# Rebuilding the first stage of a language-model tower: frames in pairs, one set of statistics for two norms, loads from two queues

## The edit

Two frames share the 128 partitions of one matmul: 17 matmuls with a block-diagonal Fourier matrix of 132 columns instead of 34 with 66, and 6 PSUM banks of 3 pairs, each handed on as it is done. The squares put frequencies 0 to 16 on partitions 0 to 63 and 16 to 32 on partitions 64 to 127, so that the projection contracts over 17 steps of 128 rows instead of 33 of 64. The second norm takes no statistics: for a variance v, norm(norm(x)) is (x - mean) / sqrt(v (1 + eps) + eps^2), made straight from the embedding in PSUM. The residual x + norm(x) becomes one multiply-add per tile with a gain and a shift, on ACT for three of the groups. One-hot words stay in one tile for all groups, interpolation weights are read in place, and the embedding of a group takes two PSUM banks instead of four. The first u uses four banks instead of two, and the projection x goes block by block as u is ready. The loads are issued from SP and ACT, with finer semaphores. `dtu` of the first pair is made on DVE instead of POOL.

```diff
-FR_BANK = BANK // (2 * FREQ)
-FR_BANKS = -(-NFR // FR_BANK)
+
+FPAIRS = NFR // 2
+FR_BANK = BANK // (4 * FREQ)
+FR_BANKS = -(-FPAIRS // FR_BANK)
+
+FHALF = FREQ // 2 + 1
...
+        def embed_bank(i):
+            return 2 * (i % 2)
+
+        def embed_tile(i, p):
+
+            return psum[:, embed_bank(i) + p // 2, (p % 2) * DM:(p % 2 + 1) * DM]
+
+        FIRST_U = (bank[6], bank[7], bank[4], bank[5])
...
+            def load(dst, src, signal):
+                sp.dma_start(dst, src).then_inc(signal, 16)
...
+            load(frame_ids[:, :], g("frame_ids"), frames_loaded)
+            load(dft[:, :], g("dft"), frames_loaded)
+            load(ids[:, :], g("ids").to_broadcast([VOCAB, TOK]), words_loaded)
+            load(vocab_col[:, :], g("vocab_col"), words_loaded)
+            load(table[:, :], g("table"), words_loaded)
...
+            load(ident[:, :], g("ident"), norm_loaded)
...
+            load(conv_bc[:, 0, :, :].rearrange("p t n -> p (t n)"), g("f_conv_w").to_broadcast([P, TAPS * DI]), fold_f_loaded)
...
-            def apply_second(i):
-
-                need(pool, transposed, i - 1)
-                pool.wait_ge(rstd_ready, 2 * i + 2)
...
+            pool.wait_ge(u_loaded, 16 * U_LOADS)
+            pool.wait_ge(fold_f_loaded, 16)
             fold_early_taps(0)
...
+            pool.wait_ge(fold_b_loaded, 16 * FOLD_B_LOADS)
+            fold_early_taps(1)
...
             fold_last_tap(0)
-            apply_second(1)
+            pool.wait_ge(a_exp, 1)
+            pool.tensor_scalar(a_neg[:, :, :, :], a_neg[:, :, :, :], -1.0, None, ALU.mult).then_inc(a_ready, 1)
...
-            make_dtu(0, 0)
-            apply_second(2)
             pool.wait_ge(fold_ready, 2)
...
+            for j in range(FR_BANKS):
+                pe.wait_ge(frame_ready, j + 2)
+                pairs = range(FR_BANK * j, min(FR_BANK * (j + 1), FPAIRS))
+                for f in pairs:
+                    at_ = 4 * FREQ * (f - FR_BANK * j)
+                    mm = pe.matmul(bank[j][0:VOCAB, at_:at_ + 4 * FREQ], frame_hot[:, f, :], dft_win[:, :],
+                                   start=True, stop=True)
+                mm.then_inc(spectrum_ready, 1)
...
+            def embed_frames(i, p):
+                t = GRP * i + p
+                pe.matmul(embed_tile(i, p)[:, EMB:DM], interp[:, t * P:(t + 1) * P], enc[:, :], start=True,
+                          stop=True).then_inc(embedded, 1)
...
+            pe.wait_ge(words_loaded, 16 * WORD_LOADS)
+            pe.wait_ge(squared, 1)
+            embed_words(0, 0)
+            embed_words(0, 1)
+            pe.wait_ge(mag_ready, FR_BANKS)
+            pe.wait_ge(proj_loaded, 16)
+            for f in range(FHALF):
+                mm = pe.matmul(bank[6][0:NFR, 0:ENC], mag[:, :, f], proj_w[:, f, :],
+                               start=(f == 0), stop=(f == FHALF - 1))
             mm.then_inc(enc_ready, 1)
+            embed_words(0, 2)
+            pe.wait_ge(interp_loaded, 16 * INTERP_LOADS)
             pe.wait_ge(enc_copied, 1)
-
-            def embed(i):
-                pe.wait_ge(hot_ready, i + 1)
-                pe.wait_ge(interp_ready, i + 1)
-                need(pe, embed_used, i)
-                for p in range(GRP):
-                    pe.matmul(bank[p][:, 0:EMB], group_hot[:, p, :], table[:, :], start=True, stop=True)
-                    mm = pe.matmul(bank[p][:, EMB:DM], interp_group[:, p, :], enc[:, :], start=True, stop=True)
-                mm.then_inc(embedded, 1)
+            embed_frames(0, 0)
+            embed_frames(0, 1)
+            embed_words(0, 3)
+            embed_frames(0, 2)
+            embed_frames(0, 3)
...
-            embed(0)
-            embed(1)
+            embed(1, (0, 1))
+            pe.wait_ge(norm_loaded, 16 * NORM_LOADS)
             transpose_group(0, bank[4:6])
-            pe.wait_ge(fold_loaded, 16 * FOLD_LOADS)
+            embed(1, (2, 3))
+            pe.wait_ge(u_loaded, 16 * U_LOADS)
             pe.wait_ge(norm_copied, 1)
-            project_first_u(0, SIDE_A)
-            project_first_u(1, SIDE_B)
-            pe.wait_ge(u_convolved, 1)
-            project_first_u(2, SIDE_A)
-            pe.wait_ge(u_convolved, 2)
-            project_first_u(3, SIDE_B)
-            embed(2)
+            pe.wait_ge(second_half_copied, 1)
+            for m in range(MI):
+                project_first_u(m, FIRST_U[m])
+            pe.wait_ge(dt_loaded, 16 * DT_LOADS)
+            project_x(0, (0,))
+            pe.wait_ge(banks23_used, 1)
+            transpose_group(1, bank[2:4])
+            pe.wait_ge(banks01_used, 1)
+            embed(2, range(GRP))
+            project_x(0, (1,))
+            project_x(0, (2,))
+            project_x(0, (3,))
+            project_dt(0, 0)
+            pe.wait_ge(u_convolved, MI)
+            transpose_group(2, bank[4:6])
+            embed(3, range(GRP))
+            project_dt(0, 1)
             pe.wait_ge(mamba_loaded, 16 * MAMBA_LOADS)
-            project_x(0)
-            project_dt(0, 0)
-            transpose_group(1, bank[4:6])
-            embed(3)
-            project_dt(0, 1)
-            transpose_group(2, bank[4:6])
-            pe.wait_ge(embed_used, GROUPS)
+            pe.wait_ge(banks01_used, 2)
...
+            act.dma_start(vocab_row[:, :], g("vocab_row")).then_inc(frames_loaded, 16)
+            act.dma_start(window[:, :], g("window")).then_inc(frames_loaded, 16)
+            act.dma_start(proj_w[:, :, :], g("proj_w").rearrange("p (f e) -> p f e", e=ENC)).then_inc(proj_loaded, 16)
+            act.dma_start(fold_w[:, 0, :, TAPS - 1, :], g("f_in_w").rearrange("(k p) n -> p k n", p=P)[:, :, 0:DI]
+                          ).then_inc(u_loaded, 16)
+            act.preload_act_table_set("sqrt_and_others")
...
+            def square(j):
+
+                at_ = bank_frames(j)
+                n = at_.stop - at_.start
+                s_ = bank[j][0:VOCAB, 0:n * 2 * FREQ].rearrange("p (f c k) -> p f c k", c=2, k=FREQ)
+                act.wait_ge(spectrum_ready, j + 1)
+                act.activation(squares[0:VOCAB, at_, :].rearrange("p f (c k) -> p f c k", c=2), s_[:, :, :, 0:FHALF],
+                               ACT.Square)
+                act.activation(squares[VOCAB:P, at_, :].rearrange("p f (c k) -> p f c k", c=2),
+                               s_[:, :, :, FREQ - FHALF:FREQ], ACT.Square).then_inc(squared, 1)
+
+            def root(j):
+                act.wait_ge(power_ready, j + 1)
+                act.activation(mag[:, bank_frames(j), :], mag[:, bank_frames(j), :], ACT.Sqrt).then_inc(mag_ready, 1)
+
+            square(0)
+            for j in range(1, FR_BANKS):
+                square(j)
+                root(j - 1)
+            root(FR_BANKS - 1)
...
+            def deviation(i):
+
+
+                act.wait_ge(norm_step, NORM_STEPS * (i + 1))
+                act.activation(std[:, i, 1, :], meanvar[:, i, :, 1], ACT.Sqrt, scale=1.0 + EPS, bias=eps[:, 1:2])
+                act.activation(std[:, i, 0, :], meanvar[:, i, :, 1], ACT.Sqrt, bias=eps[:, 0:1]).then_inc(std_ready, 1)
+
+            def add_norm(i, tiles, banks_used=None):
+
+                act.wait_ge(coef_ready, i + 1)
+                for p in tiles:
+                    r_ = resid[:, GRP * i + p, :]
+                    ins = act.activation(r_, r_ if i == GROUPS - 1 else embed_tile(i, p), ACT.Identity,
+                                         scale=gain[:, i, p:p + 1], bias=shift[:, i, p:p + 1])
+                if banks_used is not None:
+                    ins.then_inc(banks_used, 1)
+
...
+            def copy_first_half():
...
+                act.wait_ge(half_transposed, 1)
+                for k in range(KD):
+                    ins = act.activation(normT[:, k, PAD:PAD + 2 * P].rearrange("p (t n) -> p t n", t=2),
+                                         bank[4].rearrange("p (t k n) -> p k t n", t=2, k=KD)[:, k],
+                                         ACT.Identity, scale=affine[:, 0, k:k + 1], bias=affine[:, 1, k:k + 1])
+                ins.then_inc(norm_copied, 1)
...
+            act.wait_ge(eps_ready, 2)
             deviation(0)
+            act.wait_ge(norm_loaded, 16 * NORM_LOADS)
+            copy_first_half()
             deviation(1)
-            deviation(2)
...
-            cut_interp(2)
+            add_norm(0, range(GRP), banks01_used)
+            act.wait_ge(u_loaded, 16 * U_LOADS)
+            tap_first_u(0, FIRST_U[0])
+            act.preload_act_table_set("silu_and_others")
+            add_norm(1, (0, 1))
+            tap_first_u(1, FIRST_U[1])
             silu_first_u(0)
-            tap_first_u(2, SIDE_A)
+            add_norm(1, (2, 3), banks23_used)
...
             silu_first_u(3)
-            deviation(3)
+            act.preload_act_table_set("sqrt_and_others")
             act.wait_ge(low_cleared, 1)
             copy_low(0)
-            deviation(4)
+            deviation(2)
             exp_tables()
+            act.wait_ge(dt_loaded, 16 * DT_LOADS)
```

(194 more changed lines are left out.)

173 lines of the change are left out of this document (71 added, 102 removed).

## What the kernel has to compute

```python
# layer 0: embedding + magnitude of a short Fourier transform, per word of the vocabulary
word = emb_table[ids]                                   # 179 columns
sig = one_hot(ids, 64) -> (2*64, 1024)
frames = reflect_pad(sig)[:, 64*t + n] * window         # 17 frames of 64 per sequence
mag = |rfft(frames)|                                    # 33 frequencies
up = linear_interp(mag, 17 -> 1024)
x = concat(word, up @ proj_w.T + proj_b)                # proj: (64 words * 33 freq) -> 77 columns
# residual and mixer input
x = x + norm(x)                                         # norm: layer norm without scale and shift
h = norm(norm(x)) * gamma + beta                        # x here is the embedding
# then: two-direction mamba (state 16, 512 channels) on h, added to x;
# a linear layer with a low-rank term, causal attention with rope, and an fp8 MLP, each with its residual
```

## Baseline

| | before |
|---|---|
| median of the runs | 1239.99 us (1239.7 to 1241.4) |
| profiled execution: time / span | 1239.09 / 1237.3 us |
| mean granted TensorE clock | 0.877 |
| PE busy | 1012.0 us (82%) |
| DVE busy | 995.2 us (80%) |
| POOL busy | 904.4 us (73%) |
| ACT busy | 638.6 us (52%) |
| first scan of chunk 0 starts | 91.28 us |

### Its profile

The page is one execution under the profiler, slowest core; times in us unless marked ns, Lnnn a source line. Parts: engine busy times, 40 slices in busy tenths (PEclk is TensorE's granted clock), DMA queues, the critical chain, the costliest instruction groups (busy, mean ns, idle before and its releaser), DMA issues.

```text
span 1237.3 us, 13347 instructions
## 1 busy us (share of the span) xinstructions
PE 1012.0 (82%) x4502; PEld 685.5 (55%) x4502; DVE 995.2 (80%) x1137; ACT 638.6 (52%) x1033; POOL 904.4 (73%) x426
## 2 busy tenths in 40 slices
PE   6566996898699779959976997798675588989998
PEld 6334554755565565547545646655463574666554
DVE  1767899989989999999899899989999976454231
ACT  2357576456556654764675466557643421323332
POOL 2358989998988999899699989988999933111000
PEclk9966988897799789888977997898686699999999
DMA  8013444444434454444344544444485300000011
GB/s 238 0 60 130 147 136 165 141 155 150 158 136 143 149 171 153 153 138 164 117 164 153 167 145 141 153 163 139 144 274 199 122 1 1 1 1 1 1 34 34
DMA packets 85631, 149.73 MB, mean 121 GB/s; under 512 B 11873, under 2 KB 17719, under 8 KB 85145
## 3 DMA queue, kind: packets, MB, share of 16 engines
q1 hardware_dynamic: 85180, 148.37, 36.3%
q10 hardware_dynamic: 384, 0.52, 0.1%
HBM read 146.24 MB, written 2.62 MB: 120 GB/s over the span
## 4 chain that ended last, share of the span: by engine, by line
PE 48%; DVE 20%; issue 9%; ACT 7%; DMA 4%; POOL 3%; SPq 1%; POOLq 0%; DVEq 0%; ACTq 0%
PE psum L636 16%; DVE psum L1381 11%; PE psum L703 10%; PE psum L967 4%; PE psum L679 4%; DVE state L1388 4%; DVE state L1381 3%; DMA b_bc<-bc_scratch 3%; PE psum L893 3%; PE psum L869 2%; ACT psum L1078 2%; PE psum L942 2%; PE psum L856 2%; POOL state L527 1%; PE psum L663 1%
## 5 line engine op out<-in xcount | busy, mean ns | idle before, releaser
L527 POOL TENSOR_TENSOR state<-dtu,b_bc 128x1024 f32<-128x1024 f32 x256 | 597.0, 2362 | 11.8 <-PE psum L703 11.4
L703 PE MATMUL psum<-ident,state 128*128 128x128 f32 x2048 | 324.3, 319 | 166.8 <-DVE state L1388 151.9
L703 PEld LDWEIGHTS psum<-ident,state 128*128 128x128 f32 x2048 | 284.8, 166 | 260.8 <-DVE state L1388 133.9
L1078 ACT ACTIVATE psum<-dt,a_neg 128x512 f32<-128x512 f32 x512 | 332.5, 682 | 176.2 <-DVE state L1388 134.0
L538 POOL TENSOR_TENSOR state<-state,c_bc 128x1024 f32<-128x1024 f32 x88 | 207.9, 2362 | 50.1 <-issue 25.3
L1381 DVE TENSOR_TENSOR_SCAN psum<-psum,state 128x512 f32<-128x512 f32 x168 | 195.8, 1211 | 21.8 <-ACT psum L1078 19.5
L1381 DVE TENSOR_TENSOR_SCAN psum<-psum,carry,state 128x512 f32<-128x512 f32 x168 | 205.9, 1272 | 8.4 <-ACT psum L1078 8.4
L1388 DVE TENSOR_TENSOR state<-psum,c_bc 128x1024 f32<-128x1024 f32 x168 | 205.6, 1224 | 5.2
L636 PE MATMUL psum<-normT,fold_w 128*128 128x512 f32 x448 | 201.5, 592 | 0.2 <-ACT normT L1004 0.2
L636 PEld LDWEIGHTS psum<-normT,fold_w 128*128 128x128 f32 x448 | 80.6, 190 | 81.5 <-issue 81.5
L1381 DVE TENSOR_TENSOR_SCAN state<-psum,carry,state 128x512 f32<-128x512 f32 x88 | 107.8, 1267 | 3.5 <-ACT psum L1078 3.5
(11 more groups left out here) (128 smaller groups left out, 1121.9 us busy)
## 6 DMA issues: line engine op xcount, KB each, us to landing
b_bc<-bc_scratch SPq DMA_DIRECT2D x256, 256.0 KB, 3.6
c_bc<-bc_scratch SPq DMA_DIRECT2D x256, 256.0 KB, 3.6
w<-in_w SPq DMA_DIRECT2D x2, 1024.0 KB, 8.5
out<-resid SPq DMA_DIRECT2D x8, 256.0 KB, 2.1
conv_bc<-in_f_conv_w SPq DMA_DIRECT2D x1, 1024.0 KB, 8.1
conv_bc<-in_b_conv_w SPq DMA_DIRECT2D x1, 1024.0 KB, 11.6
proj_w<-in_proj_w SPq DMA_DIRECT2D x1, 635.2 KB
ids<-in_ids SPq DMA_DIRECT2D x1, 512.0 KB
```

Source lines behind the costliest of these rows:

```text
L527: pool.tensor_tensor(state[:, n % RING, :, :], dtu_s[slot_of(c)][:, 2 * pair:2 * pair + 2, :], b_bc[:, r, :].unsqueeze(1).to_broadcast([P, ...
L703: mm = pe.matmul(y_block(t, m2), state[:, n % RING, m2, t * P:(t + 1) * P], ident[:, :], is_transpose=True, start=(opens and t % 2 == 0 an ...
L1078: act.activation(banks[:, m2, :], dt_s[slot_of(c)][:, m, :], ACT.Exp, scale=a_neg[:, d, q, m:m + 1]).then_inc(decay_ready, 1)
```

## On the chip

Faster: a run takes 2.7% less time than it did.

The kernel takes 1205.27 us (median; 1203.45 to 1207.18) against 1239.85 us before. The medians lie 34.6 us apart; the ratio on record is 0.9731, 95% interval 0.9713 to 0.975, which is 33.4 us of 1239.85 (0.0269 of it). 1207 us was predicted, with 1198 to 1216 as the range.

What follows compares the result with a forecast made beforehand. The prediction took the 91.28 us chain of small steps ending in the first scan as the bound on the gain; its pieces summed to 33.7 us less, minus about 1 us for POOL's folding, giving 1207 us, range 1198 to 1216.

Steps and rivals of the forecast that it cites:

- the rival: Whole kernel, from the experiments: the work taken out was hidden and something else moved the end; no chance given.
- between the projection to 34 x 77 and the first u: Ahead of first u: one embedding group and statistics set instead of two, copy split over ACT and DVE; 12 us less.
- the copy of the low rows: From there to the scan: norms on POOL, dtu there and group 3's work queued ahead go; 9 us less of 20.75.
- the projection that halves: Projection ahead of the embeddings: its 8.69 us halve, 4.2 us less.
- the first u to the low rows: First u to low-rows copy: four u banks and x block by block save about 4 of 21 us.
- from the frames to the projection: Between frames' end and projection: squares, sum and root bank by bank, only the last bank's share left; 2 us less.
- the start of the frames: Front of the chain: frames started at 7.54 us behind four loads from one queue; two queues give 2.5 us less.
- The allowance for POOL beside DVE: Beside the first norms: DVE steps from SBUF slow down next to POOL's folding; about 1 us taken off the gain.
- The way to slower: First scans: clock of 0.50 comes earlier and lasts into them, chunk 0 takes group 3's work; about 1246 us, chance 0.01.
- The frames were to keep their 7.74 us: Frames: half as many matmuls with twice the columns, so 7.74 us as before.

## Afterwards

### Why the prediction was right, and which of its steps failed

**The main cause.** The kernel is 33.4 us faster because the chain of small steps ahead of the first scan is that much shorter: the first scan starts at 57.94 us instead of 91.28, 33.3 us earlier, and what comes behind it takes as long as it did (1147.5 us against 1146.0). The prediction took this as its frame and it held. It also holds for four more kernels, the changed one with one thing edited in each, with first scans between 53.25 and 72.48 us: their spans end 1145.1 to 1148.0 us behind the first scan. So the rival, that the gain comes on balance from less work in the chunks or is given back there, falls. The single times of experiments move by 2 to 3 us against this, as runs of one kernel do (1203.45 to 1207.18 us).

**Where the 33.3 us come from.** The prediction had 12 us less between the projection to 34 x 77 and the first u, and 9 us less between the copy of the low rows (the 48 rows that the projection x gives) and the scan; measured were 12.6 and 9.0. The 12.6 us split in three by the traces. Before, this was the first group's way:

```profile
33.10 1.41 DVE L1293 BATCH_NORM_STATS2 stats<-psum 128x6 f32<-128x256 f32 x4
...
40.79 1.38 DVE L1327 TENSOR_SCALAR norm<-norm,meanvar,rstd 128x256 f32<-128x256 f32 x4
...
47.86 1.43 ACT L1004 ACTIVATE normT<-psum,affine 128x512 f32<-128x512 f32 x2
```

From the end of the projection to the first statistics it took 6.0 us and takes 1.1 now (20.21 to 21.30 us), 4.9 less: the statistics no longer wait for a whole group's embedding and the hot words of the next. From there to the end of the second norms it took 9.1 us and takes 4.6, 4.5 less: the second statistics and the residual are gone from the chain. From there to the first u it took 7.3 us and takes 4.1, 3.2 less. Before, the copy into `normT` at 47.86 us came 2.9 us behind the transposes (44.97 us), because ACT first had the next group's root to take, whose statistics stood behind a DVE step of 2.85 us beside POOL's folding (the convolution's weights multiplied into those of u).

Two experiments put parts back. With the second norm's own statistics put back for the first group, the first scan came 7.2 us later and the kernel took 1214.32 us. With the third group's norms and the first product put back on POOL, the stretch from dt to the first scan grew by 11.3 us (16.28 against 5.01) and the kernel took 1219.02 us. So it is shown on the chip that both lie on the chain and move the end. Their prices hold in the changed kernel and are not shares of the 33.3 us: in the first, only 2.2 us are the statistics and most of the rest is four norms that waited beside POOL (7.20 us, before the change 1.38); the second costs more than the whole piece from the low rows to the scan had given (9.0 us). The other parts are read from the traces alone and were not taken apart: the two other thirds of the 12.6 us, the projection that halves (8.69 to 4.17 us, -4.2 predicted), and the first u to the low rows (21.10 to 16.26 us, -4 predicted).

**Luck in the sum.** That 33.7 us were summed and 33.3 measured is partly luck. One piece, from the frames to the projection, came out 4.1 us worse than summed; the six others each gave a little more than summed, 3.8 us in all.

**A step that failed: from the frames to the projection.** The prediction counted 2 us less, because the squares, the sum and the root now go bank by bank. It took 2.1 us more: 5.23 us instead of 3.11. In the new order DVE looks for the hot words behind the first bank's sum, and PE multiplies two tiles of them ahead of the projection; both wait for the embedding table, issued at 2.88 us and landed at 12.22, when the frames had been done for 1.4 us (10.81 us). Five sums stood behind it. So the sums did not run bank by bank behind the frames, as was foreseen; the wait for the table hid what that would have given. With the words put behind the projection, the projection started at 12.54 us, 1.85 us behind the frames, and took 2.51 us instead of 4.17. PE was granted the full clock (1.00, 2.4 GHz) through it; in the changed kernel, where PE was busy 0.13 us between 11 and 13 us, the clock had fallen to the lower of its levels (0.50, 1.2 GHz) from 13 to 16 us and was 0.64 on the mean from 16 to 21 us. The first scan came at 53.25 us, 4.7 us earlier. The time, 1202.26 us, lies 3.0 us lower, which the spread of the runs does not tell apart from nothing.

**A step right in size and wrong in cause: the start of the frames.** The prediction gave 2.5 us to the second queue. The frames started 3.2 us earlier, but with all loads issued from one queue again they started only 0.5 us later (4.81 us), the first scan came at 57.57 us and the kernel took 1205.99 us, no different. By the traces the earlier start is mostly from making hot frames for one bank before the first matmul (the first of six steps, 1.63 us for all) instead of for all 34 frames (one step of 2.42 us): DVE's first step for the frames came at 4.90 us before, at 4.20 us with one queue and at 3.70 us with two, and from it to the first matmul it was 2.64 us before and 0.61 us with either. That one queue and two gave the same time agrees with the Trainium skill, "DMA: Bandwidth & Descriptors", section "Issuing engines are not separate DMA queues": transfers started from several engines run on the same 16 DMA engines, and only issue time is saved.

**The allowance for POOL beside DVE.** The prediction took off 1 us because a DVE step can be slow beside POOL's folding. One step on 4 elements took 2.35 us, ended with a step of POOL's folding, and put off the copy that the first u waits for; PE idled 1.05 us for that copy. The size is of the right order but it depends on how the two engines happen to meet: in the kernel with norms on POOL the neighbouring step took 3.46 us and the first u began 2.56 us later. In the kernel with the second statistics, four norms from SBUF took 7.20 us, against 1.38 us for the same step before the change, where POOL held back its folding until they were done. The change, which takes the second norm from the first statistics by a formula, spares this wait too, as its norm is made from PSUM: four of these took 1.90 us beside the folding. The Trainium skill, "SBUF — State Buffer", section "Who interferes with whom", says that VectorE contends with GpSimd in its modes that use both of its port pairs, and that whichever issues first holds the shared pair for its whole instruction while the other blocks. The trace agrees, in that these waits end where POOL's steps end (the step of 3.46 us at 30.79 us, POOL's at 30.78); which mode a step ran in, no run here shows.

**The way to slower.** The prediction feared that a lower clock would come earlier and last into the scans. The granted clock was 0.50 from 60 to 70 us, as it was from 90 to 100 us before: it moved along with the first scan, and what follows the first scan took 1.5 us more (1147.5 against 1146.0), within the spread of the runs.

**Left open.** The frames were to keep their 7.74 us and took 6.50, and between 5.57 and 6.90 us in the experiments. Half as many passes with twice the columns keep the time only at the same speed: before, 68 passes (two to a matmul) took 0.11 us each; after, the first 8 between 4 and 6 us took 0.21 us each and the last 8 between 10 and 11 us 0.10. The granted clock reads 1.00 in both stretches, so it does not tell why, and no run tested it. Whether a later folding on POOL would save the waits of DVE was not tried.

### What to carry to other kernels

When a long pipeline of equal chunks follows a front, price a change of the front by one number, the start of the first chunk's first limiting step, and follow the chain to it step by step across all engines: here that gave 33.7 us for a measured 33.3, with misses of the pieces that made up for each other. A piece of work that is put into a gap must not wait for a later load than what stands behind it: here both DVE and PE passed the wait on, and PE came out of it at half its clock. And count a step as cheap only with its operands' place: here four norms from SBUF took 7.20 us beside GpSimd's folding and a step on 4 elements up to 3.46, while four norms from PSUM took 1.90.

### What was not expected of the hardware

- A step on 128 x 4 elements, 0.15 to 0.16 us with POOL idle, took 2.35 and 3.46 us beside POOL's folding, and four of 128 x 256 took 7.20 us instead of 1.38. Statistics of the same SBUF tiles, 1.40 us for four, were not slowed.
- A small load that is issued behind large ones can take long: the table, 44.8 KB, landed 9.3 us after its issue at 2.9 us, and 7.7 us after its issue at 4.3 us in the kernel with one queue, where 512 KB of fold weights went behind it instead of beside it. It landed at 12.2 and 12.0 us; which load held it was not tested.
- The same 34 passes of the projection took 4.17 us (3.76 to 4.58 in the other kernels) where PE had waited for the table before them, and 2.51 us where it had not.
